# Quantised activations transposed by transfers instead of by TensorE in a feed-forward part

**Trace summary.** The page is one execution under the profiler, slowest core; times in us unless marked ns, Lnnn a source line. Parts: engine busy times, 40 slices in busy tenths (PEclk is TensorE's granted clock), DMA queues, the critical chain, the costliest instruction groups (busy, mean ns, idle before and its releaser), DMA issues.

```text
span 2597.1 us, 42274 instructions; the slowest of 8 cores (2585.8 to 2597.1 us)
## 1 busy us (share of the span) xinstructions
PE 2335.0 (90%) x13128; PEld 985.7 (38%) x13128; DVE 2099.3 (81%) x2492; ACT 1657.3 (64%) x1956; POOL 4.2 (0%) x20
## 2 busy tenths in 40 slices
PE   3789999999999999899998689999999999999997
PEld 2333333333333333333222244444444444444443
DVE  6688989899999999899301589888888889888885
ACT  0446789898988999899999144444434444444442
POOL 0000000000000000000000000000000000000000
PEclk9889999999999999999999799999999999999998
DMA  7433232333322323442310412221111222211211
GB/s 185 106 75 77 66 77 81 79 87 82 86 74 74 82 76 75 109 139 73 89 38 9 125 43 57 58 57 48 49 55 49 58 57 57 57 51 43 57 41 49
DMA packets 99444, 185.23 MB, mean 71 GB/s; under 512 B 44192, under 2 KB 48288, under 8 KB 98080
## 3 DMA queue, kind: packets, MB, share of 16 engines
q1 hardware_dynamic: 98784, 182.50, 26.1%
q10 hardware_dynamic: 448, 0.03, 0.0%
HBM read 138.97 MB, written 43.25 MB: 70 GB/s over the span
## 4 chain that ended last, share of the span: by engine, by line
PE 36%; DVE 33%; issue 15%; DMA 8%; ACT 6%; DVEq 1%; SPq 1%; POOL 0%; ACTq 0%; POOLq 0%
PE ps_o L1526 6%; PE ps_o L1470 5%; PE ps_o L1528 4%; DVE hu L1177 4%; DVE hg L1175 4%; PE ps_a L1509 3%; DMA rb<-rr_s 3%; PE ps_b L1509 3%; ACT expb L1307 3%; PE ps_b L1557 3%; DMA rr_s<-rr 3%; PE ps_b L1560 3%; PE ps_a L1560 2%; PE ps_a L1557 2%; DVE hq L1202 2%
## 5 line engine op out<-in xcount | busy, mean ns | idle before, releaser
L1307 ACT ACTIVATE expb<-ps_a,nbias 128x1024 bf16<-128x1024 f32 x576 | 620.3, 1077 | 91.3 <-PE ps_o L1528 34.0
L1307 ACT ACTIVATE expb<-ps_b,nbias 128x1024 bf16<-128x1024 f32 (+1 forms) x576 | 592.9, 1029 | 57.2 <-PE ps_b L1509 21.8
L1526 PE MATMUL ps_o<-expb,VhX 128*128 128x512 bf16 (+3 forms) x1152 | 430.2, 374 | 22.6 <-DVE U L1028 19.8
L1528 PE MATMUL ps_o<-expb,VhX 128*128 128x512 bf16 (+3 forms) x1152 | 420.1, 367 | 0.0
L1594 PE MATMUL ps_o<-wd_sb,hqT 128*128 128x512 bf16 x1408 | 311.0, 381 | 1.6 <-ACT hqT L1356 1.6
L1557 PE MATMUL ps_b<-wg_sb,xqF 128*128 128x512 bf16 (+1 forms) x768 | 295.4, 385 | 0.2 <-ACT hu L1348 0.2
L1560 PE MATMUL ps_b<-wu_sb,xqF 128*128 128x512 bf16 (+1 forms) x768 | 292.6, 381 | 0.0
L1557 PE MATMUL ps_a<-wg_sb,xqF 128*128 128x512 bf16 (+1 forms) x768 | 279.8, 365 | 6.5 <-ACT hu L1348 6.5
L1560 PE MATMUL ps_a<-wu_sb,xqF 128*128 128x512 bf16 (+1 forms) x768 | 279.6, 364 | 0.0
L1509 PE MATMUL ps_a<-QT,KT 64*128 64x512 bf16 (+1 forms) x1152 | 220.8, 378 | 18.7 <-ACT expb L1307 11.5
L1509 PE MATMUL ps_b<-QT,KT 64*128 64x512 bf16 (+2 forms) x1152 | 213.7, 366 | 11.8 <-ACT expb L1307 5.9
(11 more groups left out here) (134 smaller groups left out, 3381.8 us busy)
## 6 DMA issues: line engine op xcount, KB each, us to landing
x_t<-L_attn_x SPq DMA_DIRECT2D x32, 512.0 KB, 5.1
rb<-rr_s SPq DMA_DIRECT2D x128, 128.0 KB, 4.0
xr<-L_attn_x SPq DMA_DIRECT2D x32, 512.0 KB, 6.0
out<-g_sb SPq DMA_DIRECT2D x32, 512.0 KB, 3.8
xv<-L_attn_x SPq DMA_DIRECT2D x30, 512.0 KB, 3.7
qv<-L_ffn_w_gate SPq DMA_DIRECT2D x22, 512.0 KB, 4.1
qv<-L_ffn_w_up SPq DMA_DIRECT2D x22, 512.0 KB, 4.2
qv<-L_ffn_w_down SPq DMA_DIRECT2D x16, 704.0 KB, 4.6
```

What stands on the lines that cost most here:

```text
L1307: ac.activation(expb[:, e % NB, :, j0:512], simp[:, :, j0:512], AF.Exp, bias=nbias[:, s % 2, w:w + 1]).then_inc(ex_ac, 1)
L1526: pe.matmul(ao0[:, j0:512], VhX[:, k, 0:128], expb[:, e % NB, 0, j0:512], start=(k == 0), stop=(k == kvmax - 1), skip_group_check=True)
L1528: pe.matmul(ao1[:, j0:512], VhX[:, k, 64:192], expb[:, e % NB, 1, j0:512], start=(k == 0), stop=(k == kvmax - 1), skip_group_check=True).t ...
```

**Timings so far.**

| what | value |
|---|---|
| median of 3 runs | 2592.61 us |
| profiled execution | 2598.65 us, span 2597.1 us |
| TensorE busy, whole span | 2335.0 us (90%) |
| VectorE busy, whole span | 2099.3 us (81%) |
| ScalarE busy, whole span | 1657.3 us (64%) |
| 1600 to 2000 us: TensorE, VectorE, ScalarE busy | 363.96, 354.44, 178.48 us |
| granted TensorE clock there, DMA share | 0.97, 0.20 |

**Reference program.**

```python
def fp4_quant_dequant(x):                  # blocks of 16 along the last dimension
    xb = x.reshape(shape[:-1] + (shape[-1] // BLOCK, BLOCK))
    scale = jnp.maximum(jnp.max(jnp.abs(xb), axis=-1, keepdims=True) / 6.0, 1e-12)
    xn = xb / scale
    idx = jnp.searchsorted(_MID, jnp.abs(xn))
    return (_GRID[idx] * jnp.sign(xn) * scale).reshape(shape)

def fp4_linear(x, w):
    return jnp.einsum('bsk,nk->bsn', fp4_quant_dequant(x), fp4_quant_dequant(w))

gate = fp4_linear(x, w_gate)               # 2816 x 1024
y = fp4_linear(x, w_up)                    # 2816 x 1024
h = jax.nn.silu(gate) * y
return fp4_linear(h, w_down)               # 1024 x 2816

x = x + s * silu(ffn(xn))
```

**Change tried.** The transposes of `hq` and `xqo` on TensorE and the copies on ScalarE are left out; SyncE issues transposing transfers from `hq` and `xqo` to `hqT` and `xqF`. `hqT` has two buffers. The writer of `hq` waits for the transfer instead of for TensorE. On ScalarE the magnitudes of the first half stand ahead of the exit of unit 4 (they stood behind it), those of x ahead of that of unit 5. In the diff declarations are left out.

```diff
@@ -561,7 +560,7 @@
         xm = sb("xm", [128, 4, C // 16])
         xqo = sb("xqo", [128, C], BF16)
         hq = sb("hq", [128, JH], BF16)
-        hqT = sb("hqT", [128, NJT, 128], BF16)
+        hqT = sb("hqT", [128, 2, NJT, 128], BF16)
         g_sb = sb("g_sb", [128, C])
         s_ld = sb("s_ld", [128, C], BF16)
         xr = sb("xr", [128, C])
@@ -832,6 +829,20 @@
                 sp.dma_start(out=xr[:], in_=x_d[sl(t), :]).then_inc(d_xs, 16)
                 sp.dma_start(out=s_ld[:], in_=s_s[sl(t), :]).then_inc(d_xs, 16)
 
+            def transpose_h(gi):
+
+                t, half = gi // 2, gi % 2
+                sp.wait_ge(hq_ve, gi + 1)
+                if half == 0 and t >= 2:
+                    sp.wait_ge(dn_pe, t - 1)
+                sp.dma_start_transpose(out=hqT[:, t % 2, sl(half, 11), :],
+                                       in_=hq[:]).then_inc(d_hT, 16)
+
+            def transpose_x(t):
+                sp.wait_ge(xo_ve, t - 1)
+                sp.wait_ge(gu_pe, 6 * (t - 1))
+                sp.dma_start_transpose(out=xqF[:, t % 2, :, :], in_=xqo[:]).then_inc(d_xT, 16)
+
             def store_out(t):
                 sp.wait_ge(fin_ve, t + 1)
                 sp.dma_start(out=out_d[sl(t), :], in_=g_sb[:]).then_inc(o_out, 16)
@@ -849,11 +860,15 @@
                 sp.wait_ge(o_s[i], 16 * NT // 2)
             load_xs(0)
             for t in range(NT):
+                transpose_h(2 * t)
                 if t + 3 < NT:
                     load_xv(t + 3)
+                if t + 2 < NT:
+                    transpose_x(t + 2)
                 if t > 0:
                     store_out(t - 1)
                     load_xs(t)
+                transpose_h(2 * t + 1)
             store_out(NT - 1)
             sp.wait_ge(o_out, 16 * NT)
 
@@ -1198,7 +1213,7 @@
                 ve.wait_ge(hab_ac, gi + 1)
                 rounded(h, c)
                 if gi > 0:
-                    ve.wait_ge(ht_pe, gi)
+                    ve.wait_ge(d_hT, 16 * gi)
                 ve.tensor_tensor(blk(hq[:]), blk(c),
                                  hm[:, 3, :].unsqueeze(2).broadcast_to([128, JH // 16, 16]),
                                  ALU.mult).then_inc(hq_ve, 1)
@@ -1215,7 +1230,7 @@
                 ve.wait_ge(xab_ac, t - 1)
                 rounded(xv[:], xc[:])
                 if t > 2:
-                    ve.wait_ge(xt_pe, t - 2)
+                    ve.wait_ge(d_xT, 16 * (t - 2))
                 ve.tensor_tensor(blk(xqo[:]), blk(xc[:]),
                                  xm[:, 3, :].unsqueeze(2).broadcast_to([128, C // 16, 16]),
                                  ALU.mult).then_inc(xo_ve, 1)
@@ -1348,15 +1363,6 @@
                 ac.activation(hu[:, gi % 2, o:o + w], gu[n % 2][:, 1, :w],
                               AF.Copy).then_inc(up_ac, 1)
 
-            def h_out(t, half):
-
-                ac.wait_ge(ht_pe, 2 * t + half + 1)
-                if t > 0:
-                    ac.wait_ge(dn_pe, t)
-                ac.activation(hqT[:, 11 * half:11 * half + 11, :].rearrange("p a b -> p (a b)"),
-                              trH[:, :, :].rearrange("p a b -> p (a b)")[:, :JH],
-                              AF.Copy).then_inc(ht_ac, 1)
-
             def gate(t):
                 ac.wait_ge(dn_pe, t + 1)
                 if t > 0:
@@ -1377,11 +1383,6 @@
             def x_mag(t):
                 ac.wait_ge(xy_ve, t - 1)
                 ac.activation(xc[:], xv[:], AF.Abs, scale=float(2 ** 22)).then_inc(xab_ac, 1)
-
-            def x_out(t):
-                ac.wait_ge(xt_pe, t - 1)
-                ac.activation(xqF[:, t % 2, :, :].rearrange("p a b -> p (a b)"), trH[:, 0, :],
-                              AF.Copy).then_inc(xe_ac, 1)
 
             ac.wait_ge(nmr_ve, 1)
             for t in range(NT):
@@ -1392,22 +1393,16 @@
                 if more:
                     x_norm(t + 2)
                 gu_out(t, 1)
-                if t > 0 and t + 1 < NT:
-                    x_out(t + 1)
                 gu_out(t, 2)
-                if t > 0:
-                    h_out(t - 1, 1)
                 gu_out(t, 3)
+                h_mag(2 * t)
                 gu_out(t, 4)
-                h_mag(2 * t)
-                gu_out(t, 5)
                 if more:
                     x_mag(t + 2)
+                gu_out(t, 5)
                 if t > 0:
                     gate(t - 1)
-                h_out(t, 0)
             h_mag(2 * NT - 1)
-            h_out(NT - 1, 1)
             gate(NT - 1)
 
         @block.tensor
@@ -1545,7 +1540,7 @@
                 if i == 0 and t < 2:
                     pe.wait_ge(d_xqF[t], 16)
                 elif i == 0:
-                    pe.wait_ge(xe_ac, t - 1)
+                    pe.wait_ge(d_xT, 16 * (t - 1))
                 if t == 0:
 
                     pe.wait_ge(d_wgu[i], 32)
@@ -1562,55 +1557,26 @@
                                   start=(cc == 0), stop=(cc == 7), skip_group_check=True)
                 r.then_inc(gu_pe, 1)
 
-            def h_tr(t, half):
-                gi = 2 * t + half
-                pe.wait_ge(hq_ve, gi + 1)
-                if gi == 0:
-                    pe.wait_ge(bg_ve, len(jobs))
-                else:
-                    pe.wait_ge(ht_ac, gi)
-                if half == 1 and t + 2 < NT:
-                    pe.wait_ge(xe_ac, t + 1)
-                for ji in range(11):
-                    r = pe.transpose(trH[:, ji // 8, sl(ji % 8)], hq[:, sl(ji)], identb[:])
-                r.then_inc(ht_pe, 1)
-
-            def x_tr(t):
-                pe.wait_ge(xo_ve, t - 1)
-                pe.wait_ge(ht_ac, 2 * t - 3)
-                for cc in range(8):
-                    r = pe.transpose(trH[:, 0, sl(cc)], xqo[:, sl(cc)], identb[:])
-                r.then_inc(xt_pe, 1)
-
             def down(t):
                 if t == 0:
                     pe.wait_ge(d_wd, 16)
                     pe.wait_ge(aon_ve, 8 * NS)
                 else:
                     pe.wait_ge(gate_ac, t)
-                pe.wait_ge(ht_ac, 2 * t + 2)
+                pe.wait_ge(d_hT, 32 * (t + 1))
                 for jt in range(NJT):
                     for hf in range(2):
                         r = pe.matmul(dnp[:, hf, :].rearrange("p (a b) -> p a b", b=128),
-                                      hqT[:, jt, :], wd_sb[:, 4 * hf:4 * hf + 4, jt, :],
+                                      hqT[:, t % 2, jt, :], wd_sb[:, 4 * hf:4 * hf + 4, jt, :],
                                       start=(jt == 0), stop=(jt == NJT - 1),
                                       skip_group_check=True)
                 r.then_inc(dn_pe, 1)
 
             for t in range(NT):
-                gate_up(t, 0)
-                if t > 0 and t + 1 < NT:
-                    x_tr(t + 1)
-                gate_up(t, 1)
-                gate_up(t, 2)
-                if t > 0:
-                    h_tr(t - 1, 1)
-                for i in range(3, 6):
+                for i in range(6):
                     gate_up(t, i)
                 if t > 0:
                     down(t - 1)
-                h_tr(t, 0)
-            h_tr(NT - 1, 1)
             down(NT - 1)
 
     return nc
```

More of the change, by code:

```diff
@@ L485, in build_nc @@
         gu = [ps_a, ps_b]
-        trH = ps_o[:, 2:4, :].bitcast(BF16)
         dnp = ps_o[:, 0:2, :]
@@ L584, in build_nc @@
         d_wd = sem("d_wd")
+        d_hT = sem("d_hT")
+        d_xT = sem("d_xT")
         o_kvb = sem("o_kvb")
@@ L630, in build_nc @@
         xab_ac = sem("xab_ac")
-        xe_ac = sem("xe_ac")
-        ht_ac = sem("ht_ac")
         gate_ac = sem("gate_ac")
@@ L638, in build_nc @@
         gu_pe = sem("gu_pe")
-        ht_pe = sem("ht_pe")
-        xt_pe = sem("xt_pe")
         dn_pe = sem("dn_pe")
```

**Estimate beforehand.** The prediction took VectorE to set the pace of the feed-forward part, at 32.3 us a tile without its wait. It summed 2592.6 - 83.9 + 5 = 2514 us, between 2490 and 2630 in 8 of 10 cases.

**After the run.** New time over old: 0.968, so faster.

The changed kernel takes 0.968 of the time before (95% interval 0.9657 to 0.9704): 2506.06 and 2506.53 us, against 2585.47, 2590.86 and 2592.61 us before.

A forecast was written before the change was run, and what follows sets the result against it.

The forecast's parts named there:

- The removed wait: Feed-forward part: VectorE's wait for ScalarE's magnitudes, 83.9 us over 64 halves, goes; a tile falls from 34.97 to 32.3 us.
- TensorE does not bound: Feed-forward part: TensorE, busy 31.8 us a tile, loses some 2.2 us of transposes, leaving 29.6, so it sets no limit.
- The slower case: Transposing transfers of h at 19 us, with writes of `hq`, make 41.2 us a tile, about 2790 us; slower: chance 0.22.
- The end: End of the kernel: a later last transpose gives back about 5 us.
- The sum: Whole kernel: 2592.6 us before, less 83.9 for the wait, plus 5 for the last transpose, makes 2514 us.

**Why the prediction was right, and what it left open.**

**The main cause.** VectorE sets the pace of the feed-forward part (with one VectorE operation of 1.32 us a tile left out, the changed kernel took 2482.1 us instead of 2506.3, and a tile 0.79 us less; 0.44 us of the rest came back as a wait that the operation had covered). Before the change it stood idle once a tile for ScalarE's magnitudes of the first half of h, 83.9 us in all; after it, 4.7 us. ScalarE works its list in order, and the magnitudes stood behind the exit of unit 4. That exit came late, since TensorE had to wait for the preceding half, transpose it, and only then begin units 3 and 4 of its six units of gate and up. The chain of waits before, 1919 to 1938 us:

```profile
1921.29 1.63 DVE hq L1202
1922.92 0.35 issue
1923.28 0.95 PE ps_o L1575 x11
1924.23 0.43 PE ps_b L1557
...
1927.22 0.24 PE ps_b L1560
...
1929.18 0.22 PE ps_a L1557
...
1932.86 0.42 issue
1933.28 0.59 ACT hu L1348
```

VectorE hands over the half before (to 1922.92), TensorE transposes it (1923.28), computes unit 3 (`ps_b`) and unit 4 (`ps_a`), ScalarE empties unit 4 (to 1933.87) and only then forms the magnitudes, and VectorE, which has waited 2.80 us for them, goes on at 1935.24. The half itself had been scaled since 1929.03. The beginnings, two rows before and two after, from the timelines of VectorE and ScalarE:

```profile
1922.83 1.62 DVE L1189 TENSOR_TENSOR hg<-hg,hu 128x1408 f32<-128x1408 f32 x1
...
1933.76 1.38 ACT L1369 ACTIVATE hu<-hg 128x1408 bf16<-128x1408 f32 x1
```

```profile
1915.56 1.62 DVE L1204 TENSOR_TENSOR hg<-hg,hu 128x1408 f32<-128x1408 f32 x1
...
1921.84 1.38 ACT L1375 ACTIVATE hu<-hg 128x1408 bf16<-128x1408 f32 x1 [5.02 <-DVE hg L1207]
```

The table gives, for one tile each, when VectorE begins with the first half and when ScalarE begins with its magnitudes, and VectorE's wait in the whole part.

| kernel | half begins | magnitudes begin | later by | all waits for them | one tile |
|---|---|---|---|---|---|
| before | 1922.83 | 1933.76 | 10.93 us | 83.9 us | 34.97 us |
| whole change | 1915.56 | 1921.84 | 6.28 us | 4.7 us | 32.07 us |
| transfers alone | 1915.14 | 1921.43 | 6.29 us | 4.7 us | 32.08 us |
| new order alone | 1910.07 | 1916.35 | 6.28 us | 11.6 us | 32.07 us |

VectorE asks for the magnitudes some 9.5 us after it began (in the changed kernel its rounding starts at 1925.08, after the half's beginning at 1915.56), when it has also scaled x, so 6.28 us is early enough even with the 1.38 us that they take, and 10.93 is not.

**The removed wait: right.** The forecast was that 83.9 us go and that a tile then takes VectorE 32.3 us. 79.2 us went, and the tile takes 32.07 us. A little more went than the wait itself: without it the rounding begins about 0.08 us before the step ahead has ended (in the changed kernel at 1925.08 against 1925.16), an estimated 2.4 us over the 30 waits that are gone.

**Which part does it: left open.** The prediction named the transposes that leave TensorE's order, ScalarE's copies and the magnitudes' new place together and did not say which of them the gain needs. The transfers alone, with ScalarE's old order, gave 2505.9 us (0.9686 of before), the new order alone, with the transposes still on TensorE, 2513.5 us (0.972), the two together 2506.3 us (0.968). Either part ends the wait: the transfers let unit 4 come early, the new order puts the magnitudes ahead of its exit. So their gains don't add. Moving some lines on one engine, with no transposing transfer at all, brings 68.7 of the 81.4 us in the profiled feed-forward part (1116.2, 1047.5 and 1034.7 us). The transfers add the other 12.7 us. In the profile 12.1 of them are waits of VectorE, most of them in the last tiles; that TensorE's transposes cause those is my reading, not shown. The timed runs are about 7 us apart, and their intervals overlap.

**TensorE does not bound: right.** Without the transposes 29.6 us a tile were forecast; it is busy 367.33 of the 400 us from 1600 to 2000, 29.5 us of a tile of 32.07. It had 31.8 before, so some 2.3 us a tile were freed, as forecast. It waits about as long as before, only for something else: 36.0 us in these 400 for `hq` before, 32.7 us after for the exits that make `ps_b` free (waits of TensorE from 1600 to 2000 us, before and after):

```profile
PE ps_o L1575 <- DVE hq L1202: 36.0, 12, 3.3
```

```profile
PE ps_b L1552 <- ACT hu L1363: 32.7, 12, 3.6
```

So the time that the transposes took on TensorE was worth nothing in the middle of the part: the tile is as long with them (32.07 us, new order alone). What the transfers brought there is that unit 4 no longer came late.

**The slower case: it did not come near.** The prediction's way to a slower kernel was that two transposing transfers and two writes of `hq` a tile become the pace. It needed 19 us for one transposing transfer of h; it lands in 3.5 us. The estimate of 4 to 8 us, scaled from plain transfers, was on the slow side. In the changed kernel `hq` is complete at 1898.14, its transfer starts at 1898.28, and `hq` is next written at 1914.01, so some 12 us are to spare.

**The end: mis-sized.** About 5 us were allowed for the last transposing transfer, which nothing covers. From the last `hq` to the last step VectorE waits 16.66 us instead of 16.14, so the term is 0.5 us.

**The sum: its closeness is partly luck.** The forecast took 83.9 us off and put 5 back, 78.9 in all; measured, the two terms are 79.2 and 0.5, or 78.7. The two errors, 4.7 and 4.5 us, cancel, and the forecast of 2514 us still lies some 7.5 us above the 2506.3 measured. About 3 of these are its base: 2592.6 us is the highest of the three times before that the result counts, and their mean is 2589.6. About 2.5 are what the feed-forward part lost beyond the two terms (81.4 us in the profile), close to the 2.4 us estimated above. The rest, about 2 us, is less than the 7 us over which the times before spread.

**What to carry to other kernels.**

When an engine that sets the pace waits for a short step on another engine, first look at what stands ahead of that step in the other engine's list: here two lines moved up gave most of what a new way of transposing gave, and the gains of the two didn't add, because both ended the same wait. To learn which part of a change matters, run each part alone; a wait that falls from 83.9 to 4.7 us shows what was gained, not which edit did it. Work taken from an engine that is not the limit (here 944 transposes of TensorE) is worth only what its place in the order held back.

**What was not expected of the hardware.**

TensorE's wait cost more than its length before the change. After it had stood idle for 2.95 us (to 1923.28), the granted clock of the next 3.8 us was 0.57 of 2.4 GHz, close to the lower of its two levels, 1.2 GHz, and seven matmuls of unit 3 came 0.43 us apart instead of 0.22. I estimate from these rows that this put unit 4 back by about 7 x 0.21 = 1.5 us, about half of VectorE's wait of 2.80 us in that tile. The windows around it (length; TensorE, weight load, VectorE, ScalarE, GpSimd busy and instructions; granted clock; share of the transfer engines; GB/s):

```profile
1919.00:1923.00 4.00, 1.33 (x9) 0.59 (x6) 3.72 (x4) 1.76 (x3) 0.00 (x0) 1.00 0.83 181
1923.20:1927.00 3.80, 3.72 (x18) 1.84 (x19) 3.59 (x5) 1.34 (x1) 0.00 (x0) 0.57 0.30 113
1927.00:1931.00 4.00, 4.00 (x20) 1.85 (x19) 3.79 (x6) 1.09 (x2) 0.00 (x0) 0.98 0.00 0
```

With ScalarE's new list alone, the transposes left on TensorE, it still waited for each such half, 1.8 us at a time (51.3 us over 29), and the clock stayed at 1.00 from 1600 to 2000 us, against 0.97 before. The window of that kernel (same columns):

```profile
1600.00:2000.00 400.00, 379.02 (x2125) 190.98 (x2123) 377.67 (x349) 189.47 (x247) 0.00 (x0) 1.00 0.17 57
```

An idle stretch of that size doesn't always bring the clock down, as the changed kernel shows in two tiles, one after the other. TensorE waits 3.40 us in both (timeline of TensorE):

```profile
1911.83 0.38 PE L1552 MATMUL ps_b<-wg_sb,xqF 128*128 128x512 bf16 x1 [3.40 <-ACT hu L1363]
...
1943.90 0.57 PE L1552 MATMUL ps_b<-wg_sb,xqF 128*128 128x512 bf16 x1 [3.40 <-ACT hu L1363]
```

The windows in which it begins again (columns as above):

```profile
1911.00:1915.00 4.00, 3.17 (x15) 1.50 (x16) 3.72 (x3) 1.45 (x4) 0.00 (x0) 1.00 0.88 300
...
1943.00:1947.00 4.00, 3.10 (x8) 1.19 (x9) 3.72 (x3) 1.52 (x4) 0.00 (x0) 0.62 0.85 284
```

The granted clock there is 1.00 in the first case, and in the second 0.62, with the matmuls of the first 3 us some 0.43 us apart as at the lower level. The Trainium skill, "TensorE: Matmul & The Clock Gate", section "What's actually happening", describes a gate that lets through a part of the pulses by how busy the engine has recently been. The fall to 0.57 and to 0.62 behind a wait agrees with that; the same wait of 3.40 us before 1.00 shows that the length of a wait alone doesn't tell here whether the clock falls.

The transposing transfers are cut small: the main queue carries 222,624 packets instead of 98,784 for 213.44 instead of 182.50 MB, so the added ones have about 250 bytes each. From 1600 to 2000 us the transfer engines' busy share rose from 0.20 to 0.35, and no engine waited for a transfer in this stretch. Only at the end did one wait for a transposing transfer: TensorE waited 14.2 us for the last half of h, most of it before VectorE had finished that half (2482.73) and the transfer was issued (2482.81).
